# Third attention's set-up and the convolution's weights placed in earlier loops and routers, and the convolution's input quantised in three sets

## The diff under test

- The keys of the fourth attention are multiplied by the head mask in the first expert loop (VectorE), its M is computed behind the first ranks of the second router, and its bias rows and VB in the second expert loop.
- The third attention's keys, values, sums and U go between the rounds of the second loop, whose rounds are written out (no hardware loop) on TensorE and ScalarE.
- The convolution's weights are reduced, made ternary, multiplied by the taps and split in the second loop, on VectorE. The taps come as a broadcast load in place of matmuls.
- The second attention's set-up moves from the first router to the end of the first attention.
- U is added to the tiles it concerns early, and the quantisation has three sets: the later tiles of the first two batches (around the load of the last results), the later tiles of the last two (its end in the convolution's first two steps), and the first tile of each batch.

```diff
@@ SyncE
+                    if layer == 1 and t == ROWS_AT:
+
+                        sp.wait_ge(r_evac, 1)
+                        sp.dma_start(rows_dram.rearrange("i b f -> b i f"), rparts).then_inc(rows_out, 16)
...
-                    sp.dma_start(cw_s[:, :], cw).then_inc(in_ff2, 16)
+                    sp.dma_start(Z[:, 0:TAPS, :], cw.unsqueeze(0).broadcast_to([P, TAPS, F2])).then_inc(in_ff2, 16)
@@ ScalarE, experts(layer)
+                if layer == 1:
+                    for i in range(1, YROUNDS):
+                        for u in range(YRING):
+                            step(i, u)
+                            if u % RING == 0:
+                                setup2((YRING * i + u) // RING - 1)
+                else:
+                    with act.Fori(1, YROUNDS) as i:
+                        for u in range(YRING):
+                            step(i, u)
...
@@ ScalarE, main
...
                 if g == 0:
+                    setup(1)
                     evac_xt(2, range(GB, B))
             experts(1)
-            setup2()
-            setup(1)
             xattn2()
@@ VectorE, experts(layer)
+                    if layer == 0:
+                        third_keys(t)
+                    if layer == 1:
+                        third_values(t)
+                        convolution(t)
...
+            def third_values(t):
+
+                if t == RING + 1:
+                    dve.wait_ge(r_mm, 1)
+                    ins = dve.tensor_copy(rrow, bank[2][0:B, :])
+                    link(ins)
+                    dve.sem_inc(r_read, 1)
...
+                if t == RING + 4:
+                    values(1)
+
+            def convolution(t):
...
+                if t == 0:
+                    dve.wait_ge(in_ff2, 48)
+                    dve.tensor_reduce(wmean[:, 0, 0:1], w1_s[:, :], AX.X, ALU.add, apply_absolute_value=True)
...
+                j = t - 2 * RING - 6
+                if 0 <= j < TAPS:
+                    link(dve.tensor_tensor(Z[:, j, :], w1_s[:, :], Z[:, j, :], ALU.mult))
+                    link(dve.tensor_copy(w1c_h[:, j, :], Z[:, j, :]))
+                    link(dve.tensor_tensor(w1c_l[:, j, :], Z[:, j, :], w1c_h[:, j, :].bitcast(F32), ALU.subtract))
...
@@ VectorE, around the third attention
+            QUANT = ((0, GB, 1, BT, 0), (GB, B, 1, BT, GB * (BT - 1)), (0, B, 0, 1, B * (BT - 1)))
...
+            def masked_tokens(batches):
+
+                for b in batches:
+                    t = b * BT
+                    ins = dve.tensor_tensor(X[:, t + 1:t + BT, :], X[:, t + 1:t + BT, :],
+                                            U[:, b, :].unsqueeze(1).broadcast_to([P, BT - 1, D]), ALU.add)
+                link(ins)
 
             def xattn2():
-                layer_norm([b * BT for b in range(B)], XNR[:, 0:B, :], x2_n)
-                query_bias_rows()
-                values(1)
+
+                dve.wait_ge(s2_evac, 2)
+                masked_tokens(range(GB))
+                quant_stats(0)
+                dve.wait_ge(ex_dn, 2 * SLOTS)
+                quant_normal(0)
+                for c in range(TOPK):
+                    combine_second(1, c)
+                quant_stats(2)
+                ln_rstd(B, QUANT[2][4])
+                for j, t in enumerate(quant_tiles(2)):
+                    c = QUANT[2][4] + j
+                    dve.tensor_scalar(XNR[:, j, :], X[:, t, :], mv[:, c, 0:1], rstd[:, c:c + 1], ALU.subtract, ALU.mult).then_inc(x2_n, 1)
+                masked_tokens(range(GB, B))
+                quant_scales(0)
...
                 link(ins)
-
-
-                dve.wait_ge(rows_out, 16)
-                quantise_x(1, BT - 1)
+                quant_round(0)
+                quant_stats(1)
                 dve.wait_ge(x2_mm, 1)
...
@@ VectorE, ffn2
-                quantise_x(0, 1)
+                quant_stats(2)
+                quant_normal(2)
+                quant_scales(2)
+                quant_round(2)
                 x_low(0)
...
                 for p in range(TILES // 2 + 2):
+                    if p == 0:
+                        quant_normal(1)
+                    if p == 1:
+                        quant_scales(1)
+                        quant_round(1)
@@ VectorE, main
             attention1_softmax(0)
-            ternary_weights()
             attention1_add(0)
             layer_norm(half(0), XN0, xn_ready)
             combine_second(0, 0)
-            weight_taps()
             choices(1, 0)
...
             experts(1, [UP1])
-            keys(1)
-            mean_value()
-            masked_result()
-            dve.wait_ge(s2_evac, 2)
-            split_taps()
-            for c in range(TOPK):
-                combine_second(1, c)
             xattn2()
@@ TensorE, setup2 (new form)
+            def setup2(r):
+
+                if r == 0:
+                    key_rows()
+                    values(1, wv3)
+                elif r == 1:
+                    pe.wait_ge(fs_sum, 1)
+                    pe.wait_ge(r_read, 1)
+                    pe.matmul(bank[2][:, 0:2], ones_f[:, :], wmean[:, 0, 0:2], start=True, stop=True).then_inc(fs_mm, 1)
+                elif r in (2, 3):
+                    pe.wait_ge(in_l2, 48)
+                    pe.wait_ge(fs_read, 1)
+                    pe.wait_ge(setup_evac, 2 * (B + 1))
+                    for c in range(2):
+                        at = (r - 2) * INNER + c * 512
+                        pe.wait_ge(s2_act, 2 * (r - 2))
+                        ins = pe.matmul(bank[2 + c][:, :], ctxT, wkv_s[:, at:at + 512], start=True, stop=True)
+                    ins.then_inc(s2_mm, 1)
+                elif r == 4:
+                    pe.wait_ge(s2_act, 4)
...
@@ TensorE, experts(layer) and main
+                if layer == 1:
+                    for i in range(1, ROUNDS):
+                        setup2(i - 1)
+                        round_of(i, RING)
+                else:
+                    with pe.Fori(1, ROUNDS) as i:
+                        round_of(i, RING)
...
             attention1_scores(2, 0)
-            means()
             attention1_values(0)
-            taps()
             logits(3, 0, gate1)
             ranks(1, 0)
+            setup(1, wq3)
             transposes(2, range(GB, B))
...
             experts(1, [UP1], DOWN1)
-            pe.wait_ge(in_w3, 16)
-            keys(wk3)
-            setup2()
-            masked_result()
-            setup(1, wq3, wv3)
             xattn2()
```

More of the change, by code:

```diff
@@ L184, in build @@
         kT = sb("kT", [P, B, K], F32)
-        with nc.sbuf_tensor("bias_rows", [P, E * D], BF16) as bias_rows:
-            pass
+        bias_rows = sb("bias_rows", [P, E * D], BF16)
         M = sb("M", [P, B, HK], F32)
@@ L244, in build @@
         WA = sb("WA", [P, 2, E, 512], F32)
+        with nc.sbuf_tensor("pad_rows", [P, (E + 1) * RING, D + 2], F32) as pad_rows:
+            pass
         with ExitStack() as l2_tiles:
@@ L723, in experts @@
                     step(0, u)
-                with act.Fori(1, YROUNDS) as i:
-                    for u in range(YRING):
-                        step(i, u)
+                if layer == 1:
[8 more added lines that the diff above has]
+                            step(i, u)
                 for u in range(STEPS % YRING):
                     step(YROUNDS, u)
+                    if layer == 1 and u == 0:
+                        setup2(YROUNDS * YRING // RING - 1)
                 activate(SLOTS - 1, (SLOTS - 1) % RING)
@@ L740, in attention1, with halves @@
                                    ACT.Copy).then_inc(a1_ptc, 1)
-            def setup2():
-                for i, dst in enumerate((kall, vall)):
-                    act.wait_ge(s2_mm, i + 1)
+            def setup2(r):
+                def halves(dst, scale=1.0):
+                    act.wait_ge(s2_mm, r - 1)
                     for c in range(2):
[L746 to L752, removed]
+                        act.activation(dst[:, c * 512:(c + 1) * 512], bank[2 + c][:, :], ACT.Copy, scale=scale).then_inc(s2_act, 1)
+                if r == 2:
+                    halves(kall)
+                elif r == 3:
+                    halves(vall)
+                elif r == 4:
+                    act.wait_ge(r_evac, 1)
+                    halves(vsum)
+                elif r == 5:
+                    act.wait_ge(rows_out, 16)
+                    halves(attn2, 1.0 / K)
+                elif r == 6:
+                    act.wait_ge(s2_mm, 5)
+                    act.activation(vo[:, :], bank[2][:, 0:D], ACT.Copy).then_inc(s2_evac, 1)
+                elif r == 7:
+                    act.wait_ge(s2_mm, 6)
+                    act.activation(U[:, :, :], bank[3][:, :].rearrange("p (b d) -> p b d", b=B), ACT.Copy).then_inc(s2_evac, 1)
             def xattn2():
@@ L831, in link, with ln_stats @@
                 dve.wait_ge(dve_chain, n[0])
-            def ln_stats(tiles):
+            def ln_stats(tiles, at=0):
                 for j, t in enumerate(tiles):
```

(184 more changed lines are left out.)

104 lines of the change are left out of this document (30 added, 74 removed).

## The program it belongs to

```python
# x: 4 batches x 512 tokens x 128; ctx_1024: 4 x 32 x 128
x = x + _L1_ffn_ref(_layernorm(x))          # top 2 of 8 experts, relu, biases
x = x + _L2_xattn_ref(_layernorm(x), ctx_1024)
x = x + _L2_ffn_ref(_layernorm(x))
x = x + _L3_xattn_ref(_layernorm(x), ctx_1024, ctx_1024, mask)   # 16 heads, biases

def _L2_xattn_ref(x, context, Wq, Wkv, Wout, bout):
    # 16 heads of 64; k, v from the context alone
    mask = j_idx % n_q == i_idx              # token i sees only key i; a token past the 32nd sees none,
    sim = jnp.where(mask, sim, max_neg)      # so its softmax is even: the mean of the values
    return (softmax(sim) @ v) @ Wout + bout

def _L2_ffn_ref(x, w1, conv_w, conv_b, w2):
    # bit_linear: activations rounded to 8 bits by each token's largest element,
    #             weights to -1, 0, 1 by the mean of their absolute values
    h = bit_linear(x, w1)                                # 128 -> 512
    h = silu(depthwise_conv1d(h, conv_w, conv_b))        # 3 taps over the tokens
    return bit_linear(h, w2)                             # 512 -> 128
```

## Where the time went without the edit

| | |
|---|---|
| times of three runs | 742.91, 742.27, 739.18 us |
| profiled execution, time | 739.05 us |
| its span in the profile | 737.3 us |
| mean granted TensorE clock | 0.812 |
| TensorE (PE) busy | 521.5 us, 71% |
| VectorE (DVE) busy | 441.1 us, 60% |
| ScalarE (ACT) busy | 217.4 us, 29% |
| GpSimd (POOL) busy | 237.0 us, 32% |
| second expert loop, first row loaded to last output | about 299 to 383 us |
| set-up behind it, up to the last additions to X | 383 to 401 us |
| third attention and quantisation | 406 to 454 us |
| convolution's block | 454 to 507 us and on |

### Its profile

How to read it: one execution, slowest core, us unless ns; L and a number is a source line. 1 busy time by engine, 2 the same in 40 slices (tenths; PEclk the granted TensorE clock), 3 DMA queues, 4 the chain that set the end, 5 groups by cost and what they waited for, 6 DMA issues and landing times.

```text
span 737.3 us, 12157 instructions
## 1 busy us (share of the span) xinstructions
PE 521.5 (71%) x3472; PEld 437.3 (59%) x3473; DVE 441.1 (60%) x1608; ACT 217.4 (29%) x557; POOL 237.0 (32%) x292
## 2 busy tenths in 40 slices
PE   4998905499968242677878424995998319989991
PEld 2676604499966142566753223773676219989991
DVE  8888572123378856222254995888788846545553
ACT  1453103145531000234422001432543103333330
POOL 6000067744530334545540000000000378843331
PEclk9999556889985555789989666997998559999997
DMA  9999712222240001222221008003000022211124
GB/s 219 180 177 260 219 44 72 65 58 70 85 145 4 22 25 33 73 62 75 75 91 57 2 1 243 1 1 114 1 1 1 22 61 60 61 47 50 50 91 128
DMA packets 70922, 56.18 MB, mean 76 GB/s; under 512 B 8123, under 2 KB 63716, under 8 KB 70717
## 3 DMA queue, kind: packets, MB, share of 16 engines
q1 hardware_dynamic: 64061, 41.60, 24.6%
q0 software_dynamic: 6816, 14.07, 5.8%
HBM read 31.45 MB, written 24.19 MB: 75 GB/s over the span
## 4 chain that ended last, share of the span: by engine, by line
PE 45%; issue 23%; DVE 19%; DMA 3%; POOLq 3%; another core or an unknown queue 2%; SPq 1%; ACT 1%; POOL 1%; DVEq 0%; ACTq 0%
PE bank L1782 13%; PE bank L1796 7%; PE bank L1603 5%; POOLq L575 3%; PE bank L1661 2%; PE bank L1692 2%; PE bank L1647 2%; DMA xrow<-xw 2%; PE bank L1770 2%; DVE X L1142 1%; DVE stats L835 1%; DMA YT<-yt 1%; PE bank L1500 1%; DVE XW L859 1%
## 5 line engine op out<-in xcount | busy, mean ns | idle before, releaser
L563 POOL DMA_INDIRECT xw<-XW,slot_i x96 | 93.6, 975 | 308.8 <-DVE slot_i L1014 269.0
L1782 PE MATMUL bank<-xT,wcur 128*128 128x128 f32 x1092 | 158.3, 292 | 29.6 <-issue 16.6
L1782 PEld LDWEIGHTS bank<-xT,wcur 128*128 128x128 f32 x1092 | 144.1, 203 | 34.6 <-issue 28.1
L579 POOL DMA_INDIRECT yt<-Y,dest_i x117 | 112.9, 965 | 129.9 <-ACT Y L709 70.2
L1101 DVE COPY wcur<-WA 128x512 f32 x78 | 36.8, 473 | 59.0 <-PE bank L1782 47.1
L1770 PE MATMUL bank<-ident,xrow 128*128 128x128 f32 x117 | 34.8, 298 | 36.2 <-DMA xrow<-xw 34.8
L1116 DVE TENSOR_TENSOR hT<-gb,bank 128x512 f32<-128x512 f32 x39 | 26.8, 687 | 49.3 <-ACT gb L701 44.3
L701 ACT ACTIVATE hT<-bank 128x512 f32<-128x512 f32 (+1 forms) x78 | 38.3, 492 | 54.7 <-PE bank L1784 24.3
L696 ACT ACTIVATE xT<-bank 128x128 f32<-128x128 f32 x117 | 32.3, 276 | 60.1 <-PE bank L1770 38.0
L709 ACT ACTIVATE Y<-bank 128x128 f32<-128x128 f32 x117 | 32.6, 279 | 58.0 <-PE bank L1796 29.7
L1101 DVE COPY wcur<-WC 128x384 f32 x39 | 14.4, 369 | 54.4 <-PE bank L1784 35.6
(11 more groups left out here) (346 smaller groups left out, 1042.2 us busy)
## 6 DMA issues: line engine op xcount, KB each, us to landing
xw<-pad_rows SPq DMA_DIRECT2D x34, 260.0 KB, 9.3
xrow<-xw SPq DMA_DIRECT2D x117, 65.0 KB
YT<-yt SPq DMA_DIRECT2D x24, 256.0 KB, 3.7
WA<-in_fc_dram SPq DMA_DIRECT2D x16, 256.0 KB, 6.5
WA<-in_pj_dram SPq DMA_DIRECT2D x8, 256.0 KB, 5.8
WB<-in_fc_dram SPq DMA_DIRECT2D x8, 256.0 KB, 4.9
WB<-in_pj_dram SPq DMA_DIRECT2D x8, 256.0 KB, 6.2
yt<-Y,dest_i POOLq DMA_INDIRECT x117
```

The source lines that it names most:

```text
L563: pool.indirect_dma_start(out=xw_dram, out_offset=bass.IndirectOffsetOnAxis(ap=slot_i[:, choice, tile:tile + 1], axis=0), in_=XW[:, tile, ...
L579: pool.indirect_dma_start(out=yt_dram, out_offset=bass.IndirectOffsetOnAxis(ap=dest_i[:, t:t + 1], axis=0), in_=Y[:, s, :], in_offset=None ...
L1782: ins = pe.matmul(dst, wcur[:, s4, at:at + P], xT[s4 % 2][:, :], start=True, stop=not L["bias"])
```

## Measured

The edit saved 2.6% of the run time.

The changed kernel takes 721.67 us (median of four runs; 719.09 to 724.49), against 741.51 us for the kernel before beside it: ratio 0.9736, interval 0.9686 to 0.9787, 19.8 us faster. The profiled execution took 719.09 us, its span is 717.3 us, its mean granted clock 0.816.

What follows compares the result with a forecast made beforehand. It took TensorE and ScalarE in turn to bound the set-up behind the second loop, and VectorE the stretch before the convolution. -9.5 - 13.5 - 3 + 14 + 2.5 = -9.5 us, perhaps 1.5 more: 731 us, 720 to 742.

Steps and rivals of the forecast that it cites:

- perhaps 1.5 us more: Whole kernel: a further gain of perhaps 1.5 us from the written-out rounds and a TensorE that idles less.
- the growth of the second expert loop: Second expert loop: TensorE, busy 44.6 of 59 us, gets about 19 us more; the loop grows by 14 us.
- 3 us forecast between the two mixtures: Between the mixtures: the taps' products (1.89 us) and the reductions go, about 3 us saved in all.
- 2.5 us forecast for a delay in the convolution: Convolution's first two steps: the six tiles handled there delay it by 2.5 us.
- mostly adds: Second loop: some added TensorE work falls into idle time, but in-order work between rounds mostly lengthens the loop; 14 us taken.
- The additions were forecast to follow the loop's end by 9 us: Behind the second loop: with the set-up gone, VectorE's last additions follow the loop's end by 9 us, not 18.5.
- 9.5 forecast: From the second loop's end to the last additions: 9.5 us saved by taking the set-up away.
- 13.5 forecast: Attention's end to convolution's first matmul: VectorE's quantisation leaves about 17.5 us instead of 31, so 13.5 us saved.
- M's four matmuls behind the first ranks: Between the mixtures: M's four matmuls fit where TensorE waits for places and norms.

## Afterwards

### Why the prediction was right in direction and 9 us short

The forecast was 731 us, between 720 and 742, and faster; the kernel took 721.67 us, 19.8 us less than before, near the lower end of the range. Its sum was -9.5 us, with perhaps 1.5 us more. The large error is one term, the growth of the second expert loop; the smaller errors (3 us forecast between the two mixtures, 2.5 us forecast for a delay in the convolution) point the other way.

**Main cause.** Two moves won about 10 us each, and the loop that took in the moved work did not grow. The third attention's keys, values, their mean and U used to stand between the end of the second expert loop and the last additions to X; now the additions begin at 389.5 us in place of 401.15, and 9.7 us are won from the loop's end to the attention's result. The quantisation in three sets wins 13.3 us between that result and the convolution's first product and gives 3.7 us back inside the convolution. With the third attention's part alone put back behind the loop, and everything else of the change kept, the kernel took 0.9994 (0.9964 to 1.0024) of the time before: the 19.8 us were gone. That is more than the part itself won, since the first quantised set needs U and goes with it: in that run the additions began 27.2 us behind the loop's end, against 18.6 in the kernel before and 7.9 in the changed one.

**The step that failed: the loop was forecast to grow by 14 us.** The argument was that TensorE was busy 44.6 of 59 us, that about 19 us were to be added, and that work put in order between rounds "mostly adds". Its last product came 1.0 us earlier instead, although VectorE also got 12.7 us and ScalarE 6.2 us more to do in the 80 us from 302 to 382. TensorE's moved groups add up to 20.4 us busy in the changed trace (19.5 where overlaps are counted once); the largest are these (busy, mean ns):

```profile
L1597 PE MATMUL bank<-wkv_s,w 128*128 128x512 f32 x8 | 3.9, 606 | 0.0
L1534 PE MATMUL bank<-kbd,bq_cols 128*4 128x512 f32 x8 | 3.6, 592 | 0.0
L1612 PE MATMUL bank<-wout_s,attn 128*128 128x128 f32 x16 | 2.0, 278 | 0.0
```

Where did they go? TensorE's idle time in the 80 us from 302 to 382 fell from 21.1 to 8.0 us, which took in 13.1 us. Most of the rest came from the loop's own products, which ran faster: over the whole loop they kept TensorE busy for 64.6 us before and for 60.0 after. The granted clock over the stretch is 0.89 before and 0.96 after. At the loop's end (377 to 382 us) the kernel before, after a wait of 3.85 us for a row load, ran at a granted clock of 0.51, the lower level (1.2 GHz), the changed one, after a wait of 1.08 us, at 1.00, the upper (2.4 GHz). The same four products, before and after:

```profile
377.30 1.17 PE L1796 MATMUL bank<-WC,hT 128*128 x4
```

```profile
378.25 0.66 PE L1869 MATMUL bank<-WC,hT 128*128 x4
```

The Trainium skill says of the gate that sets this clock, in "TensorE: Matmul & The Clock Gate", part 1, that it is set "based on how busy the PE has been recently"; these two traces agree.

**Two explanations were tried.** One was that the written-out rounds paid for the work. The kernel before with nothing but written-out rounds took 1.0009 (0.9983 to 1.0036) of its time: they pay nothing, and what the forecast allowed for them (part of 1.5 us) was not there. The other, that the loop had room for the work as it was, held: 20 matmuls, 18.6 us at the full clock, put into the loop of the kernel before with its hardware loop kept, cost 0.2% (0 to 0.4%), at most 3 us. And of two variants of the changed kernel on one chip, the one with 12.6 us of the moved work taken out of the loop took 93.3 us from the writing of the slots' table, where the loop begins, to the last product, against 94.5 with all of it in; the kernel before with nothing but written-out rounds took 92.3 on that chip. So the 20 us cost some 2 us there, one execution each, and nothing on the chip of the first result (90.0 before, 89.1 after). TensorE's work did not set the length of this loop. That it waits for others was visible in the kernel before, from 296 to 384 us (total, times, longest):

```profile
PE bank L1782 <- ACT xT L696: 13.0, 10, 2.5
PE bank L1770 <- DMA xrow<-xw: 5.5, 2, 3.9
PE bank L1782 <- issue: 3.5, 1, 3.5
```

```profile
PE bank L1855 <- ACT xT L700: 5.0, 5, 2.7
PE bank L1843 <- DMA xrow<-xw: 3.1, 2, 2.0
```

The first fence is before, the second after. TensorE waited 18.5 us for rows to be copied or loaded, and 3.5 us more for nothing that the profile shows; after, 8.1 us for rows. Those handovers run on other engines whether or not TensorE waits for them. Which of them paces the slots (row load, ScalarE's copies, the puts) was not isolated.

**The second miss: 3 us between the two mixtures.** It was forecast that the products with the taps (1.89 us) and the reductions would come off the path. They were on the chain as the trace drew it, but the time was not to be had. The changed kernel's timeline where they stood:

```profile
235.95 2.18 DVE L1229 SCALAR_TENSOR_TENSOR X<-YT,gates,X 128x128 f32<-128x128 f32 x8
236.36 3.45 PE L1799 MATMUL bank<-w,XT 128*128 128x8 f32 x16
...
239.92 0.22 DVE L995 TENSOR_TENSOR lg<-bank,br_all 128x64 f32<-128x64 f32 x1 [1.78 <-PE bank L1799]
```

VectorE now idles 1.78 us for the router's logits, which TensorE finishes at 239.8. Before, the taps' products filled that very gap and ran 0.2 us past it, so they cost 0.2 us and not 1.89. The reductions did cost time: they stood inside the second attention's softmax, whose steps on VectorE took 3.6 us (219.35 to 222.96) and take 3.0 without them (219.77 to 222.76). But the changed kernel came to that softmax 0.4 us later. Its first expert loop had begun 0.9 us earlier (slots' table at 106.4 in place of 107.3), but the load of that loop's last results was issued no earlier (200.26 against 200.05); why was not looked for. The router's logits were read at 239.92 in place of 240.29, and where the second loop starts 0.1 us is left.

**What held.** The additions were forecast to follow the loop's end by 9 us; they begin 7.9 us behind it, wait a second time for the load and go on at 9.7. The attention's result came 9.7 us sooner relative to the loop's end (9.5 forecast). From the attention's result to the convolution 13.3 us were won (13.5 forecast), by doing half of twelve tiles before and half inside the convolution. There VectorE now waits 0.79 us for TensorE's last product of the attention, so moving still more of the quantisation away would not shorten the path up to that product. With the quantisation put back into two calls and all else kept, the kernel took 0.9844 of the time before in place of 0.9736, which is 8.0 us (3 to 13 by the two intervals); by its trace 11.3 us lost ahead of the convolution and 3.3 us got back in it. The delay in the convolution was 3.7 us, forecast as 2.5: VectorE's last step on the second set ends at 444.9, and TensorE, at 445.04, had waited 3.58 us for it. M's four matmuls behind the first ranks cost nothing, as forecast.

The sum as measured: -0.1 (up to the loop) - 0.8 (the loop) - 9.7 - 13.3 + 3.7 + 0.2 (behind the convolution) = -20.0 us, the difference between the two spans (737.3 and 717.3).

### What to carry to other kernels

Work whose inputs are ready early belongs in a loop ahead, on an engine that waits for others there; what it will cost is not its duration times the engine's busy share, but must be read from what the engine waits for: if another engine or a load ends those waits, added work can be nearly free. Here about 20 us of it fell on 21 us of idle time and cost 0 to 2 us; 8 us of idle time are left, so a second load of that size could not be free in the same way. Before betting on it, put idle work of the same size into the loop and time it; that is a ten-line test. And a group that stands on the chain is worth only as much as the next input is early: look for what the engine would wait for if the group were gone.

### What the hardware showed that was not expected

- Writing out the 8 rounds of a hardware loop on TensorE and the 3 of ScalarE changed nothing (1.0009, 0.9983 to 1.0036). The Trainium skill ("Runtime: NRT & Kernel Launch", "Instruction fetch mechanics") calls a taken branch to code that is not among the pages already fetched a fetch stall and gives it as a reason for full unrolling; in this loop of some 80 us the measurement shows no gain from it.
- Early in the second loop ScalarE and VectorE both stop for several microseconds with no releaser that the profile can name ("remote"). Before, then changed, then with the 20 idle matmuls:

```profile
314.04 0.36 DVE L1101 COPY wcur<-WC 128x384 f32 x1 [6.65 <-remote]
```

```profile
319.37 0.28 ACT L700 ACTIVATE xT<-bank 128x128 f32<-128x128 f32 x1 [9.65 <-remote]
```

```profile
321.89 0.36 DVE L1101 COPY wcur<-WC 128x384 f32 x1 [10.95 <-remote]
```

In the changed kernel TensorE does the bias rows and VB from 308.6 to 315.5, and ScalarE stands still from 309.7 to 319.4. In each of the three stretches from 300 to 322 us the profile has one packet of 0.02 MB on an instruction queue (q8); whether it has to do with the pause was not tested. That part of the moved work fits into it is read from the trace only.
